# Decoder layer: the first chunk's routing moved behind the last exponents, the expert choice made with the eight largest, four banks for expert results, the chunk loop written out

**Profile.** How to read it: one execution, slowest core, us unless ns; L and a number is a source line. 1 busy time by engine, 2 the same in 40 slices (tenths; PEclk the granted TensorE clock), 3 DMA queues, 4 the chain that set the end, 5 groups by cost and what they waited for, 6 DMA issues and landing times.

```text
span 2070.2 us, 43591 instructions
## 1 busy us (share of the span) xinstructions
PE 1940.9 (94%) x15754; PEld 756.5 (37%) x15754; DVE 1726.5 (83%) x3001; ACT 1396.9 (67%) x2606; POOL 1510.5 (73%) x718
## 2 busy tenths in 40 slices
PE   5569999999999999999999999999999998899998
PEld 2323333333333333333333333333333322466766
DVE  6868888888888989898989898989898986688886
ACT  3447777777777777777777777777777776444443
POOL 1229898989898989898989898989898988300000
PEclk8769999999999999999999999999999999999999
DMA  4332232322222232323232323232322220000000
GB/s 124 103 94 70 69 88 74 84 77 80 79 79 81 77 83 75 83 75 84 74 85 73 85 73 85 73 85 73 85 74 67 74 69 22 9 11 21 11 11 11
DMA packets 112510, 142.37 MB, mean 69 GB/s; under 512 B 19117, under 2 KB 89214, under 8 KB 112302
## 3 DMA queue, kind: packets, MB, share of 16 engines
q1 hardware_dynamic: 85896, 76.94, 15.8%
q10 hardware_dynamic: 25766, 60.60, 8.6%
q0 software_dynamic: 640, 2.10, 0.3%
HBM read 76.82 MB, written 6.29 MB: 40 GB/s over the span
## 4 chain that ended last, share of the span: by engine, by line
PE 70%; ACT 15%; DVE 7%; issue 4%; SPq 1%; DMA 1%; ACTq 0%; POOL 0%; DVEq 0%; POOLq 0%
PE x_ps_o L1435 28%; PE x_ps_s L1418 11%; ACT x_weights L887 10%; PE x_ps_r L1402 6%; PE x_ps_r L1674 5%; PE x_ps_s L1666 4%; PE x_ps_r L1492 3%; DVE x_top L991 2%; PE x_ps_r L1501 2%; PE x_ps_r L1510 2%; PE x_ps_r L1525 2%; PE x_ps_r L1496 2%; ACT x_neg L782 1%; ACT x_ps_g L803 1%; DVE x_nat L1341 1%
## 5 line engine op out<-in xcount | busy, mean ns | idle before, releaser
L683 POOL TENSOR_TENSOR x_weights<-x_weights,x_gate_T 128x1024 f32<-128x1024 f32 x576 | 1352.1, 2372 | 213.3 <-ACT x_weights L887 210.8
L887 ACT ACTIVATE x_weights<-x_ps_s 128x512 f32<-128x512 f32 x1664 | 904.7, 597 | 415.1 <-PE x_ps_s L1418 405.7
L991 DVE TENSOR_REDUCE x_top<-x_ps_r 128x2 f32<-128x800 f32 (+1 forms) x1024 | 989.2, 988 | 201.3 <-PE x_ps_r L1402 182.4
L1435 PE MATMUL x_ps_o<-x_weights,x_values 128*32 128x512 f32 x6656 | 890.7, 607 | 8.8 <-ACT x_o_sb L793 4.4
L1402 PE MATMUL x_ps_r<-x_k_aug,x_q_aug 57*128 57x400 bf16 (+1 forms) x2048 | 338.7, 338 | 16.7 <-DVE x_top L991 15.6
L1418 PE MATMUL x_ps_s<-x_q_aug,x_k_aug 60*128 60x256 bf16 x3328 | 327.0, 275 | 23.2 <-ACT x_weights L887 10.8
L1418 PEld LDWEIGHTS x_ps_s<-x_q_aug,x_k_aug 60*128 60x128 bf16 x3328 | 102.3, 94 | 639.1 <-ACT x_weights L887 508.0
L1223 DVE TENSOR_TENSOR x_weights<-x_weights,x_ps_g 128x1024 f32<-128x1024 f32 x256 | 310.2, 1212 | 14.2 <-ACT x_weights L887 7.1
L1435 PEld LDWEIGHTS x_ps_o<-x_weights,x_values 128*32 128x32 f32 x6656 | 133.7, 108 | 197.5 <-issue 123.8
L1341 DVE SCALAR_TENSOR_TENSOR x_nat<-x_ps_r,x_nat 128x128 f32<-128x128 f32 x480 | 134.7, 345 | 49.0 <-PE x_ps_r L1674 40.1
L1402 PEld LDWEIGHTS x_ps_r<-x_k_aug,x_q_aug 57*128 57x128 bf16 x2048 | 99.9, 94 | 157.3 <-DVE x_top L991 88.1
(11 more groups left out here) (200 smaller groups left out, 1613.2 us busy)
## 6 DMA issues: line engine op xcount, KB each, us to landing
x_k_aug<-x_k_part SPq DMA_DIRECT2D x896, 52.0 KB
x_nat<-in_mask_BxSxS_ik_dram ACTq DMA_DIRECT2D x16, 1601.0 KB, 6.6
x_nat<-in_fside_BxSxS_dram ACTq DMA_DIRECT2D x16, 1601.0 KB, 7.2
x_keys<-in_ctx_dram SPq DMA_DIRECT2D x16, 768.0 KB
x_q_aug<-x_q_part SPq DMA_DIRECT2D x224, 32.0 KB
x_q_aug<-x_top_part SPq DMA_DIRECT2D x192, 2.0 KB
x_dram<-x_weights ACTq DMA_DIRECT2D x8, 256.0 KB, 2.6
x_x_q<-x_dram SPq DMA_DIRECT2D x16, 128.0 KB, 2.2
```

The source lines that it names most:

```text
L683: pool.tensor_tensor(w[:, :, 0:SQ], w[:, :, SQ:], gate_T[:, t, :].unsqueeze(1).to_broadcast([P, HG, SQ]), ALU.mult)\
L887: act.activation(w[:, 2 * e:2 * e + 2, SQ:], ps_s[e][:, :].rearrange("p (h q) -> p h q", h=2), ACT.Exp).then_inc(exp_ready, 1)
L991: dve.tensor_reduce(top4[:, :, :].rearrange("p (e i) h -> p e i h", e=2)[:, :, j * QT + qt, part], bank_pair(m)[:, :, 0:PART[part]], AX_X, ...
L1435: last = pe.matmul(ps_o[32 * j:32 * j + 32, :], values[u][:, t, (DH + 1) * h:(DH + 1) * h + 32], ring(u, g, t)[:, place, :], start=(t == 0 ...
```

**Starting point.**

| what | us |
|---|---|
| device time, median of 3 (lowest to highest) | 2072.63 (2069.87 to 2073.45) |
| the profiled execution: its time / its span | 2071.94 / 2070.2 |
| busy over the span: TensorE, VectorE, GpSimd, ScalarE | 1940.9, 1726.5, 1510.5, 1396.9 |
| end of the last gate product on GpSimd | 1783.74 |
| first product of chunk 0; first weighted sum of chunk 0 | 1787.76; 1792.41 |
| stretch 1740 to 1780 (40 us): busy TensorE, VectorE, GpSimd | 32.96, 24.27, 32.72 |
| stretch 1900 to 1960 (60 us): busy TensorE, VectorE | 58.67, 50.73 |
| one table load of ScalarE; eight router products | 1.28; 0.96 |

**Computes.**

```python
# 8 batches of 256 queries and 1600 keys, 16 heads of 8; D = 128
logits = jnp.einsum('bhqd,bhkd->bhqk', q, k) / jnp.sqrt(dh) + neg[:, None]
attn = jax.nn.softmax(logits, axis=-1) * group_prob[:, None]
out = jnp.einsum('bhqk,bhkd->bhqd', attn, v)
...
# n tokens, E = 15, K = 3, H = D = 128
shared = jax.nn.relu(xt @ sW1 + sb1) @ sW2 + sb2
probs = jax.nn.softmax(xt @ router_W + router_b, axis=-1)
top_p, top_i = jax.lax.top_k(probs, K)
cw = jnp.zeros((n, E)).at[jnp.arange(n)[:, None], top_i].set(top_p)
h = jax.nn.relu(jnp.einsum('nd,edh->neh', xt, eW1) + eb1)
ye = jnp.einsum('neh,ehd->ned', h, eW2) + eb2
return shared + jnp.einsum('ned,ne->nd', ye, cw)
```

**Modification.** Nothing of chunk 0's layer norm, router and choice is left in the last batch but its variance, now at slot (3, 4). The root, the copies, the router products, the exponent and the choice come after the last exponents, and the first products of the experts are put among them. The choice takes the eight largest of each row, sets all but the first three of them to -1, replaces the matching values by 0 and subtracts. `prob` is padded with five columns of -1. Expert results go to four banks, and the router's output to the bank of the shared expert. The loop over chunk pairs is written out as a Python loop.

```diff
 # slots of the last batch
-        jobs.update({(2, 5): "b1", (2, 9): "x2T"})
+        jobs[2, 5] = "b1"
-    if last:
-        jobs[3, 0] = "route"
...
-        ps_h, ps_y = [ps_s[0], ps_s[1]], [ps_r[:, 0, :], ps_r[:, 1, :]]
-        ps_acc, ps_x, ps_e = ps_r[:, 2, :], ps_r[:, 3, :], ps_g[:, :, :].rearrange("p t q -> p (t q)")
+        ps_h, ps_y = [ps_s[0], ps_s[1]], [ps_r[:, 0, :], ps_r[:, 1, :], ps_o, ps_g[:, :, :].rearrange("p t q -> p (t q)")]
+        ps_acc, ps_x = ps_r[:, 2, :], ps_r[:, 3, :]
...
 # ScalarE, the last batch's slots
-                        if (g, t) == (2, 3):
-                            root_x2(0)
-                        if (g, t) == (3, 2):
-                            exponent(0)
 # ScalarE, experts(...)
                     relu(c * JOBS + e, e)
+                    if first and e == 0:
+                        exponent(0)
 # ScalarE, all_experts()
+                root_x2(0)
+                copy_x2T(0, 0)
                 copy_sums(B * SLOTS - 1 + LAG, side_number[B - 1]["sum2"])
...
 # VectorE, the last batch's slots
-                    if is_last and (g, t) == (2, 1):
+                    if is_last and (g, t) == (3, 4):
                         variance(0, 0, 0)
-                    if is_last and (g, t) == (2, 4):
-                        dve.wait_ge(small_loaded, 16 * 6)
-                        dve.wait_ge(set_up, 3)
-                        normalize(0, 0, 0)
-                    if is_last and g == 3 and 4 <= t < 10:
-                        weigh(0, 0, 0, t - 4)
 # VectorE, weigh(...)
-                if stage == 1:
-                    dve.tensor_tensor(tied[:, :, :, :], other, own, ALU.is_equal).then_inc(step, 1)
-                if stage == 2:
-                    dve.tensor_tensor(above[:, :, :, :], other, own, ALU.is_gt).then_inc(step, 1)
...
+                if stage == 1:
+                    for t in range(TT):
+                        last = dve.max(best[:, t, :], prob[:, t, 0:E])
+                    last.then_inc(step, 1)
+                    dve.wait_ge(step, base + 9)
+                    dve.memset(best[:, :, TOP_E:], -1.0).then_inc(step, 1)
+                if stage == 2:
+                    for t in range(TT):
+                        last = dve.match_replace(others[:, t, :], best[:, t, :], prob[:, t, :], 0.0)
+                    last.then_inc(rank_ready, 1)
+                    dve.wait_ge(rank_ready, c + 1)
+                    dve.tensor_tensor(cw[u][:, :, :], prob[:, :, 0:E], others[:, :, 0:E], ALU.subtract).then_inc(cw_ready, 1)
 # VectorE, all_experts()
-                dve.sem_inc(o_read, 2)
+                dve.sem_inc(o_read, 4)
+                normalize(0, 0, 0)
+                shift(0, 0)
+                for stage in range(3):
+                    weigh(0, 0, 0, stage)
 # TensorE, experts(...)
+                    if prepare and e == E:
+                        pe.wait_ge(shifted_ready, c + 2)
                     second(c * JOBS + e, e, u)
                     if first and e == 2:
+                        pe.wait_ge(shifted_ready, 1)
                         job(FRONT_END, "turn", None, None, SIDE_END)
 # TensorE, all_experts()
+                pe.wait_ge(x2T_copied, 1)
                 hidden(0, 0, 0)
+                route(0, 0)
                 experts(0, 0, True, first=True)
 # TensorE, VectorE and ScalarE alike
-                with pe.Fori(0, PAIRS) as i:
-                    for u in range(2):
-                        experts(i * 2 + (1 + u), 1 - u, True)
+                for c in range(1, CHUNKS - 1):
+                    experts(c, c % 2, True)
 # TensorE, epilogue()
+                    if back == LAG - 1:
+                        pe.wait_ge(m_read, B * G * STEPS)
+                        pe.wait_ge(d_read, SIDE_END)
+                        pe.wait_ge(f_read, FRONT_END)
+                        turn_x2(0, 0)
```

More of the change, by code:

```diff
@@ L192, in cross_pass @@
         ctx_T, k_f = keys[:, PK:2 * PK], keys[:, 2 * PK:3 * PK]
-        earlier = s.sb("earlier", [P, E, E])
+        prob = s.sb("prob", [P, TT, E + 8 - TOP_E])
         eps2 = s.sb("eps2", [P, 1])
@@ L275, in cross_pass @@
         logit, peak, shifted, expd = in_nat(TT, E), in_nat(TT), in_nat(TT, E), in_nat(TT, E)
-        sum_e, inv_sum, prob, rank = in_nat(TT), in_nat(TT), in_nat(TT, E), in_nat(TT, E)
+        sum_e, inv_sum, others, best = in_nat(TT), in_nat(TT), in_nat(TT, E + 8 - TOP_E), in_nat(TT, 8)
         cw = [in_nat(TT, E) for _ in range(2)]
-        above = in_neg(TT * E, E).rearrange("p (t i) j -> p t i j", t=TT)
-        tied = in_values(TT * E, E).rearrange("p (t i) j -> p t i j", t=TT)
         x2T = [in_values(CH) for _ in range(2)]
@@ L344, in cross_pass @@
         var2_ready, std2_ready = s.sem("var2_ready"), s.sem("std2_ready")
-        above_ready, rank_ready = s.sem("above_ready"), s.sem("rank_ready")
+        rank_ready = s.sem("rank_ready")
         res_ready, res_free = s.sem("res_ready"), s.sem("res_free")
@@ L437, in bank @@
         def bank(kind, number):
-            if (kind, number) in (("d", SIDE_END), ("f", FRONT_END), ("d", SIDE_END + 1)):
-                return ps_o[:, :]
+            if (kind, number) == ("d", SIDE_END):
+                return ps_x
+            if (kind, number) in (("f", FRONT_END), ("d", SIDE_END + 1)):
+                return ps_acc
             return ps_r[:, banks_of[kind, number][0], :]
@@ L618, in _ @@
             pool.memset(eps2[:, :], EPS).then_inc(set_up, 1)
[L619 to L622, removed]
+            pool.memset(prob[:, :, E:], -1.0).then_inc(set_up, 1)
             pool.memset(ones_bf[:, :], 1.0).then_inc(made, 1)
@@ L761, in copy_job @@
                     act.activation(b1, ps_f[:, 0:JOBS], ACT.Copy).then_inc(f_read, 1)
-                elif name == "x2T":
-                    act.activation(x2T[0], ps_f, ACT.Copy).then_inc(f_read, 1)
                 elif name == "row":
@@ L930, in copy_x2T @@
             def copy_x2T(c, u):
-                act.wait_ge(x2T_ready, c)
+                act.wait_ge(x2T_ready, c + 1)
                 act.activation(x2T[u][:, :], ps_x[:, :], ACT.Copy).then_inc(x2T_copied, 1)
@@ L964, in all_experts @@
             def all_experts():
+                root_x2(0)
+                copy_x2T(0, 0)
                 copy_sums(B * SLOTS - 1 + LAG, side_number[B - 1]["sum2"])
                 act.wait_ge(exp_ready, 2 * B * SLOTS + 2)
-                act.wait_ge(f_read, front_number[B - 1]["x2T"] + 1)
+                act.wait_ge(f_read, FRONT_END)
                 act.sem_inc(h_copied, 2)
@@ L970, in all_experts @@
                 experts(0, 0, True, first=True)
-                with act.Fori(0, PAIRS) as i:
-                    for u in range(2):
-                        experts(i * 2 + (1 + u), 1 - u, True)
+                for c in range(1, CHUNKS - 1):
+                    experts(c, c % 2, True)
                 experts(CHUNKS - 1, 1, False)
@@ L1227, in cycle @@
                         sweep(*step)
-            PREP = 11
+            PREP = 10
             def over(ap, n):
@@ L1260, in shift @@
             def shift(c, base):
-                dve.wait_ge(router_ready, c)
-                dve.tensor_tensor(logit[:, :, :], ps_e[:, 0:TT * E].rearrange("p (t e) -> p t e", t=TT),
+                dve.wait_ge(router_ready, c + 1)
+                dve.tensor_tensor(logit[:, :, :], ps_acc[:, 0:TT * E].rearrange("p (t e) -> p t e", t=TT),
                                   b_router[:, :].unsqueeze(1).to_broadcast([P, TT, E]), ALU.add).then_inc(step, 1)
[L1264 to L1274, removed]
                 dve.wait_ge(step, base + 4)
@@ L1280, in weigh @@
             def weigh(c, u, base, stage):
-                other = prob[:, :, :].unsqueeze(2).to_broadcast([P, TT, E, E])
-                own = prob[:, :, :].unsqueeze(3).to_broadcast([P, TT, E, E])
                 if stage == 0:
@@ L1289, in weigh @@
                     dve.wait_ge(step, base + 7)
-                    dve.tensor_tensor(prob[:, :, :], expd[:, :, :], over(inv_sum[:, :], E), ALU.mult).then_inc(step, 1)
+                    dve.tensor_tensor(prob[:, :, 0:E], expd[:, :, :], over(inv_sum[:, :], E), ALU.mult).then_inc(step, 1)
                 if stage == 1:
                     dve.wait_ge(step, base + 8)
-                    dve.tensor_tensor(tied[:, :, :, :], other, own, ALU.is_equal).then_inc(step, 1)
-                if stage == 2:
-                    dve.tensor_tensor(above[:, :, :, :], other, own, ALU.is_gt).then_inc(step, 1)
@@ L1296, in weigh @@
[L1296 to L1305, removed]
+                    pass_wait(dve, passed)
@@ new lines, in weigh @@
+                    for t in range(TT):
[3 more added lines that the diff above has]
+                    dve.memset(best[:, :, TOP_E:], -1.0).then_inc(step, 1)
+                if stage == 2:
+                    dve.wait_ge(step, base + 10)
+                    pass_wait(dve, passed)
+                    for t in range(TT):
```

(46 more changed lines are left out.)

2 lines of the change are left out of this document (removed).

**Estimate beforehand.** GpSimd was taken to bound the last batch and TensorE the expert stage; 7.5 + 13 - 3.5 = 17 us saved gave 2055.6 us, stated as 2056 us, range 2047 to 2066 us.

**After the run.** Run time went down by 0.87%.

| | us |
|---|---|
| device time before, median (lowest to highest) | 2073.04 (2069.87 to 2074.28) |
| device time after, median (lowest to highest) | 2053.18 (2050.14 to 2057.61) |
| ratio after to before, 95% interval | 0.9913 (0.9900 to 0.9925) |
| the profiled execution after: its time / its span | 2057.61 / 2055.8 |

The kernel became faster by 19.9 us between the medians, 0.9 to 1%. The profiled execution of after is the longest of its four, so the two spans lie only 14.4 us apart.

The account below looks back on a forecast made before the run.

Parts of the forecast that it names:

- three terms: Last two head groups 7.5 us saved, expert stage about 13 us saved, seam 3.5 us charged.
- Last batch, forecast 7.5 us: Last batch: with chunk 0's work gone from the slots, GpSimd sets the pace of the last two groups; 7.5 us saved.
- the 11.9 us of idle time: Last batch: all idle spells of GpSimd from 1734 us on; some stays, as in earlier groups.
- Expert stage, forecast 13 us: Expert stage, TensorE the limit: loop turns, waits for VectorE and low-clock products removed; about 13 us gained.
- 5.6 us for the two turns of the hardware loop: Expert stage: two loop turns cost TensorE 2.8 us of issue time each; written out, they go.
- 6.4 us of TensorE waiting for VectorE: Expert stage: TensorE waits for VectorE to empty a bank; more banks and fewer passes should remove it.
- The 1.8 us of waits for ScalarE: Expert stage: TensorE's waits for ScalarE, 1.8 us, stay.
- The clock was forecast to give 1 us: Expert stage: low-clock products behind TensorE's gaps may give 1 us more.
- two more banks and a lighter VectorE: Expert stage: two more banks and five 1.1 us passes fewer per chunk should remove TensorE's 6.4 us wait.
- The seam, forecast a loss of 3.5 us: Seam: router products cost TensorE 1 to 2 us, VectorE's first sum comes later, second relu waits; 3.5 us charged.
- The rival for slower: Eight-largest and replace instructions cost 1.1 us each, 8 a chunk; seam holds TensorE 10 us; near 2080 us; slower 0.03.
- most of 4 us: Seam: VectorE's first sum comes some 4 us later; four banks take up most of that.

**Why the prediction was right, and where its steps were not.**

The forecast was 2056 us with 2047 to 2066 us; measured were 2053.18 us. The direction and the range held. Of its three terms one was 4.8 us too small, one 4.0 us too large, and one met its size with other parts than it named. That the total came within 3 us is in part luck: the two large errors nearly cancel.

**The main cause** of the gain is that VectorE no longer runs the five comparison passes of the choice where other engines wait for what it does next. Before, the first expert chunk's norm, router and choice of experts ran on VectorE and ScalarE in the middle of the last attention batch. There they delayed the exponents that GpSimd, the fullest engine of that stretch, needs. The choice was the heavy part: five passes with 900 elements and a small last step, 11.8 us of VectorE (3.16 + 3.25 + 2.10 + 1.09 + 1.08 + 1.11 us). With only the new choice put into the kernel before, left in its slots, the last batch ended 8.7 us earlier (55.7 us for 64.5 us; 57.2 us in a second kernel with that choice in the same slots), TensorE's idle time in the expert stage fell from 8.2 to 3.8 us, and the kernel took 2058.83 us, against 2072.88 us of the kernel before in the same comparison: 14.0 of the 19.9 us. With two more small edits, which put the next chunk's variance and norm one job later, it took 2055.27 us against 2073.55 us, 18.3 us less. The other parts reach nearly as far without it: the whole change with the old choice took 52.1 us in the last batch and 2059.01 us (2053.82 to 2061.99 us), 13.9 us less than before. So the parts remove largely the same waits, and their gains do not add.

**Last batch, forecast 7.5 us, measured 12.3 us.** The mechanism was right: GpSimd idled because exponents came late. The term was mis-sized. The forecast let 4.4 of the 11.9 us of idle time that it had counted stay; over the whole stretch it went from 12.8 to 2.4 us. It also read GpSimd's products as fixed at 2.4 us, while five of them beside the comparisons took 13.35 us and five without took 11.65 us: VectorE's two-input passes and GpSimd's products held each other up, which showed as 3.16 us for a pass that takes 1.09 us elsewhere. And it left out TensorE's clock, which was 0.57 from 1770 to 1778 us before, after a wait of 4.12 us, and 1.00 in the whole stretch after.

**Expert stage, forecast 13 us, measured 9.0 us** from the transposes for chunk 1 on. The step that failed counted one loss twice: 5.6 us for the two turns of the hardware loop, and 6.4 us of TensorE waiting for VectorE. Timeline of the kernel before, VectorE at both turns and TensorE at the first:

```profile
1896.07 1.13 DVE L1341 SCALAR_TENSOR_TENSOR x_nat<-x_ps_r,x_nat 128x128 f32<-128x128 f32 x4 [2.99 <-issue]
...
1897.34 1.13 PE L1674 MATMUL x_ps_r<-x_keys,x_k_part 128*128 128x128 f32 x8 [1.68 <-DVE x_nat L1341]
...
1966.87 1.13 DVE L1341 SCALAR_TENSOR_TENSOR x_nat<-x_ps_r,x_nat 128x128 f32<-128x128 f32 x4 [2.90 <-issue]
```

The "issue" of the chain is VectorE coming back 2.99 and 2.90 us late from the turns. TensorE's loss for the first, 1.68 us, was already among the 6.4 us; at the second it did not stand at all, running at 1.2 GHz there. With the hardware loop kept in the otherwise changed kernel TensorE had 0.2 us of idle time and the kernel took 2054.65 us, beside 2053.18 us: writing it out earned nothing measurable. With the new choice alone, the same loop and two banks, VectorE stood only 1.26 us at a turn, as at other ends of chunks. Its comparisons no longer run up to the turn; that this is the reason was not tested by itself.

Two smaller steps were wrong as well. The 1.8 us of waits for ScalarE were forecast to stay, and 0.2 us is left. The clock was forecast to give 1 us, and it took some: behind the transposes for chunk 1 it cost 5.1 us after and 3.4 us before. All of TensorE's idle time there, 8.0 us before, went. Each such wait costs more than the profile calls idle: around the one of 1.03 us at 1838 us the starts of the products lie 1.27 us further apart than without one. For nine waits that makes about 2 us, an estimate from these rows; 8.0 + 2 - 1.7 us is close to the 9.0 us.

**Which part removed those waits.** The forecast named two more banks and a lighter VectorE. The banks were not needed: with two banks and the rest of the change TensorE stood 0.3 us. What did count is a thing that the forecast did not look at, though the diff has it: the next chunk's variance and norm stand one job later, further from the norm of the finished chunk. With only the new choice and this shift put into the kernel before, TensorE stood 0.3 us and the kernel took 2055.27 us; with the shift taken back out of the two-bank kernel TensorE stood 5.1 us, 3.8 of them in the chunks, and it took 2059.56 us. Two combinations were not run: the shift with the old choice and two banks, so that the cheaper choice is needed in this stage is not shown, and four banks without the shift, so that banks alone would do it is not shown either.

**The seam, forecast a loss of 3.5 us, measured 3.4 us** between the last gate product and the transposes for chunk 1. The choice was forecast to end 12.5 us after the last gate product and VectorE's first sum to come some 4 us later than before; the sum came 12.6 us after it, against 8.7 us before. The router's products took 1.73 us, inside the 1 to 2 us given. But the loss is made of other parts than the forecast named. The transposes of x2 were to hide under the last gate product; they started 1.0 us after it, and the first expert product came 1.1 us later than before. The router's products moved the next product by 1.6 us, and about 0.7 us is TensorE's lower clock (0.50 from 1780 to 1786 us). For VectorE's late first sum TensorE did not stand at all: it had 0.2 us of idle time, for ScalarE. With two banks in place of four it had 0.3 us at a low clock, and 1.3 us in another two-bank kernel where the clock was 1.00, so the four banks take up little here and not most of 4 us.

**The rival for slower,** eight instructions as dear as a comparison pass each, did not come about: they took 162 ns and 165 ns, with 83 ns for a load, and not 1.1 us.

**What stays open.** The move, the banks and the written-out loop together separate 2055.27 us from 2053.18 us, and the ranges of the two (2052.39 to 2056.24 and 2050.14 to 2057.61 us) overlap. The profiles say that the move takes 3.5 to 5 us from the last batch (52.2 us for 55.7 and 57.2 us) and costs 3.4 us at the seam measured against before, so a small net gain is plausible and not shown.

**What to carry to other kernels.**

Work that is put into slots of a stage costs what it costs beside that stage's engines, not what the same instruction takes elsewhere: look its duration up in the very stretch, and follow who waits for the next instruction on its engine. Before adding buffers or writing out a loop, ask which single gap the waits stand behind; here moving two pieces of VectorE's work by one job took away waits for which two more banks had been planned. And never add the "issue" of a chain to the waits of another engine without seeing whose sequencer it was.

**What the runs showed of the hardware.**

Two behaviours I had not expected.

VectorE's operations with two SBUF inputs and GpSimd's products stretched each other: 2.3 us for a 60-element product that takes 0.22 us alone, in both the kernel before and the one with the new choice alone; four of the eight-largest instruction, which has one input, took 0.40 us beside the same GpSimd products and 0.40 us at the seam without them.

TensorE's granted clock fell in the middle of full work. Windows of the kernel after, with busy time of TensorE first and the granted clock third from the end:

```profile
1840.00:1851.00 11.00, 11.00 (x60) 7.64 (x58) 7.26 (x37) 4.77 (x7) 0.00 (x0) 1.00 0.01 2
1851.00:1854.40 3.40, 3.40 (x11) 2.37 (x11) 0.69 (x1) 0.69 (x1) 0.00 (x0) 0.53 0.00 0
1854.40:1884.90 30.50, 30.50 (x177) 22.30 (x175) 24.16 (x107) 14.56 (x22) 0.76 (x1) 1.00 0.06 18
1884.90:1888.70 3.80, 3.80 (x12) 2.65 (x12) 1.02 (x3) 0.69 (x1) 0.00 (x0) 0.55 0.00 0
```

TensorE has no idle time in these rows, and the clock still goes from 2.4 to 1.2 GHz and back. At 1851 us it had just ended the products with 15 rows of weights that close a chunk; the falls of the kernel before, at 1927.5 and 1961.9 us, stand at the same place. There were one (the change with two banks) to four (the change with the hardware loop kept) such falls in the stage, with nearly the same work. In the trace of after each costs about 1.7 us, which is the size of the differences between many of the medians above. The Trainium skill, "TensorE: Matmul & The Clock Gate", section "What's actually happening", says that the lower clock is the default and activity lifts it. By that rule, the seam of the kernel after agrees: after 2.49 us of idle time the clock was 0.50. Such a wait is not always followed by a fall: in the kernel with two banks and the variance and norm back in their old slots the clock stayed at 1.00 after 2.58 us of idle time at the same place. The falls at the ends of chunks follow no idle time, and what sets them off stays open.
